# A graph network with attention and experts on one core: running key maximum beside the gathers, relation one-hots of a tile in one operation

## The diff under test

In the node stage, the key matmuls, the maximum of each tile, the maximum over tiles and its transposition are left out. The relation one-hots of a tile's nine groups are made by one VectorE operation, double-buffered by tile; the nine target one-hots stay one operation each.

In the first 49 bodies of the gather stage, the keys come out transposed (channels on the partitions). VectorE takes their negated maximum, the new running minimum of that, the gap to the old one, and copies it; ScalarE takes the exponential with that bias in two halves, and the exponential of the gap. TensorE transposes the exponentials back, ScalarE copies them, and the context of the tile goes into PSUM by itself; in the next body VectorE scales the context held in SBUF by the exponential of the gap and adds the tile's to it.

```diff
 # node stage, VectorE
-                    one_hots(c_toh[k], R, typ_t, g).then_inc(sem("ct_oh"), 1)
...
+                    dve.tensor_tensor(c_toh[s_], iota[:, 0:R].unsqueeze(1).broadcast_to([P, CPT * GRP, R]),
+                                      span(typ_t, t_ * (CPT * GRP), CPT * GRP).unsqueeze(2).broadcast_to([P, CPT * GRP, R]), ALU.is_equal).then_inc(sem("ct_toh"), 1)
...
-                    dve.wait_ge(*upto("n0_km_mm", t_ + 1))
-                    dve.tensor_reduce(at(kmax, t_), bank[6][:, 0:C].rearrange("p (k n) -> p k n", k=KC)[:, :, 0:rows_of(t_)],
-                                      AX, ALU.max).then_inc(sem("n0_km"), 1)
...
-            dve.tensor_reduce(kmax1, kmax.rearrange("p t k -> p k t"), AX, ALU.max).then_inc(sem("kmax"), 1)
-            dve.wait_ge(*upto("kmax_mm", 1))
-            dve.tensor_scalar(negmax, bank[0][0:1, 0:C], -1.0, None, ALU.mult).then_inc(sem("negmax"), 1)
 # node stage, TensorE
-                    for m in range(KC):
-                        for k in range(KC):
-                            last = mm(bank[6][:, P * m:P * m + P], w_k0[:, k, P * m:P * m + P], xnt[s_][:, P * k:P * k + P], start=k == 0, stop=k == KC - 1)
-                    last.then_inc(sem("n0_km_mm"), 1)
...
 # gather stage, VectorE, step 0
+                for k in range(KC):
+                    dve.scalar_tensor_tensor(m_ctx[:, k, :], m_ctx[:, k, :], m_keep[:, k:k + 1], bank[2 + k][:, 0:P + 1],
+                                             ALU.mult, ALU.add).then_inc(sem("m1_acc"), 1)
 # step 1
+                    dve.tensor_reduce(m_red, bank[4][:, 0:C].rearrange("p (k n) -> p k n", k=KC)[:, :, 0:r], AX, ALU.max, negate=True).then_inc(sem("m1_red"), 1)
...
+                    dve.tensor_tensor(m_low, m_old, m_red, ALU.min).then_inc(sem("m1_low"), 1)
...
+                    dve.tensor_tensor(m_gap, m_low, m_old, ALU.subtract).then_inc(sem("m1_gap"), 1)
...
+                    dve.tensor_copy(m_old, m_low).then_inc(sem("m1_old"), 1)
 # ScalarE, step 1
-                        act.activation(m_ek, bank[4][:, 0:C], ACT.Exp).then_inc(sem("m1_ek"), 1)
+                        for k in range(KC):
+                            act.activation(m_ekt[:, P * k:P * k + P], bank[4][:, P * k:P * k + P], ACT.Exp, bias=m_low[:, k:k + 1]).then_inc(sem("m1_ekt"), 1)
+                        act.activation(m_keep, m_gap, ACT.Exp).then_inc(sem("m1_ekt"), 1)
 # step 2
+                        act.activation(m_ek, bank[6][:, 0:C], ACT.Copy).then_inc(sem("m1_ek"), 1)
 # TensorE, step 0
-                    mm(bank[4][:, 0:C], ones[0:1, :], negmax, start=True, stop=False)
-                    for k in range(KC):
-                        mm(bank[4][:, 0:C], m_xnt[:, P * k:P * k + P], w_k0[:, k, :], start=False, stop=k == KC - 1)
+                    for n_ in range(KC):
+                        for k in range(KC):
+                            mm(bank[4][:, P * n_:P * n_ + P], w_k0[:, k, P * n_:P * n_ + P], m_xnt[:, P * k:P * k + P], start=k == 0, stop=k == KC - 1)
 # step 2
+                    pe.wait_ge(*upto("m1_ekt", 3 * m + 3))
...
+                    transposes(bank[6], m_ekt).then_inc(sem("m1_ekt_mm"), 1)
 # step 3 (was step 2)
                         last = mm(bank[2 + k][:, 0:P + 1], m_ek[0:r, P * k:P * k + P], m_v[0:r, (P + 1) * k:(P + 1) * (k + 1)],
-                                  start=isinstance(m, int) and m == 0, stop=is_last(m), skip_group_check=True)
+                                  start=True, stop=True)
```

More of the change, by code:

```diff
@@ L89, in build @@
         for steps in (
-                "n0_t n0_xnt n0_xn n0_var n0_rstd n0_init n0_gst n0_gag n0_gmv n0_st n0_ag n0_km n0_km_mm "
+                "n0_t n0_xnt n0_xn n0_var n0_rstd n0_init n0_gst n0_gag n0_gmv n0_st n0_ag "
                 "n0_y_mm0 n0_y_mm1 n0_y_mm2 n0_y_mm3",
-                "m1_k_mm m1_v_mm m1_ek m1_v m1_ctx_mm m1_root m1_ga m1_gate m1_hg m1_hg_t m1_hgt m2_xb m2_g_mm m2_sig m2_pr m2_prt_mm m2_prt m2_f_mm m2_out",
+                "m1_k_mm m1_v_mm m1_red m1_low m1_gap m1_old m1_ekt_mm m1_ek m1_v m1_ctx_mm m1_root m1_ga m1_gate m1_hg m1_hg_t m1_hgt m2_xb m2_g_mm m2_sig m2_pr m2_prt_mm m2_prt m2_f_mm m2_out",
                 "f1_x1 f1_st f1_ag f1_var f1_rstd f1_xn f1_t f1_xnt f1_l_mm f1_mx f1_lg f1_ex f1_sm f1_rs f1_sw "
@@ L136, in build @@
         for lane, first, count_, then_ in (
-                ("early_0", "ct_oh", 2 * NT * CPT, "s_t_mm"), ("early_1", "ct_mm", NT * CPT, "s_xt"), ("early_2", "g0_toh", NPR + 3, "s_h_mm"),
+                ("early_0", "ct_oh", NT * CPT, "s_t_mm"), ("early_1", "ct_mm", NT * CPT, "s_xt"), ("early_2", "g0_toh", NPR + 3, "s_h_mm"),
                 ("early_3", "g0_look_mm", NPR + 2, "s_h"), ("early_4", "g0_wsel", NPR + 1, "s_y_mm"), ("early_5", "g0_wgt", NPR + 1, "s_y"),
                 ("early_6", "edges_in", 48, "s_out"), ("early_7", "w0_in", 16 * 9, "w_moe_in"), ("early_8", "gate_w", 4, "s_t"),
-                ("early_9", "gate_w_mm", 2, "s_wt"), ("early_a", "gate_b", 1, "r_sel"), ("early_b", "kmax", 1, "r_pos"),
-                ("early_c", "kmax_mm", 1, "r_rank_mm"), ("early_d", "negmax", 1, "r_tiles"), ("early_e", "zerob", 1, "r_count_mm")):
+                ("early_9", "gate_w_mm", 2, "s_wt"), ("early_a", "gate_b", 1, "r_sel"), ("early_b", "kmax", 0, "r_pos"),
+                ("early_c", "kmax_mm", 0, "r_rank_mm"), ("early_d", "negmax", 0, "r_tiles"), ("early_e", "zerob", 1, "r_count_mm")):
             take_turns(lane, first, count_)
@@ L290, in build @@
         bias0_b = ar.take(C)
-        kmax = ar.take(NT * KC).rearrange("p (t k) -> p t k", k=KC)
-        kmax1 = ar.take(KC)
-        negmax = ar.take(C, FP32, 1)
         after_weights0 = ar.at
@@ L309, in build @@
         c_oh = [ar.take(GRP * P, BF16).rearrange("p (j n) -> p j n", j=GRP) for _ in range(CPT)]
-        c_toh = [ar.take(GRP * R, BF16).rearrange("p (j n) -> p j n", j=GRP) for _ in range(CPT)]
+        c_toh = [ar.take(CPT * GRP * R, BF16).rearrange("p (j n) -> p j n", n=R) for _ in range(2)]
         zerob = ar.take(512, BF16)
@@ L339, in build @@
         m_ek = ar.take(C)
+        m_ekt = ar.take(C)
+        m_ctx = ar.take(KC * (P + 1)).rearrange("p (k n) -> p k n", k=KC)
+        m_red = ar.take(KC)
+        m_low = ar.take(KC)
+        m_old = ar.take(KC)
+        m_gap = ar.take(KC)
+        m_keep = ar.take(KC)
         m_v = ar.take(2 * (P + 1))
@@ L973, in _ @@
                     if due(t_ - 1):
-                        act.wait_ge(*upto("n0_km_mm", t_ - 1))
+                        act.wait_ge(*upto("n0_y_mm3", t_ - 1))
                     if due(16 * n_):
@@ L1009, in _ @@
                     if m1 is not None and h == 1:
-                        act.wait_ge(*upto("m1_k_mm", m1 + 1))
+                        act.wait_ge(*upto("m1_gap", m1 + 1))
                         if due(m1):
-                            act.wait_ge(*upto("m1_ctx_mm", m1))
-                        act.activation(m_ek, bank[4][:, 0:C], ACT.Exp).then_inc(sem("m1_ek"), 1)
+                            act.wait_ge(*upto("m1_ekt_mm", m1))
+                        for k in range(KC):
+                            act.activation(m_ekt[:, P * k:P * k + P], bank[4][:, P * k:P * k + P], ACT.Exp, bias=m_low[:, k:k + 1]).then_inc(sem("m1_ekt"), 1)
+                        act.activation(m_keep, m_gap, ACT.Exp).then_inc(sem("m1_ekt"), 1)
                         act.wait_ge(*upto("m1_v_mm", m1 + 1))
@@ L1017, in _ @@
                             load_keys(m1 + 1)
+                    if m1 is not None and h == 2:
+                        act.wait_ge(*upto("m1_ekt_mm", m1 + 1))
+                        if due(m1):
+                            act.wait_ge(*upto("m1_ctx_mm", m1))
+                        act.activation(m_ek, bank[6][:, 0:C], ACT.Copy).then_inc(sem("m1_ek"), 1)
                     if m1 is not None and h == 3:
@@ L1371, in _ @@
                     variance("n0", xin[s_], stats[s_], mv[s_], veps[s_][:, 0:1], t_, (f"n0_in{s_}", 16 * (n_ + 1)))
+                    if due(t_ - 1):
+                        dve.wait_ge(*upto("ct_mm", CPT * (t_ - 1)))
+                    dve.tensor_tensor(c_toh[s_], iota[:, 0:R].unsqueeze(1).broadcast_to([P, CPT * GRP, R]),
+                                      span(typ_t, t_ * (CPT * GRP), CPT * GRP).unsqueeze(2).broadcast_to([P, CPT * GRP, R]), ALU.is_equal).then_inc(sem("ct_toh"), 1)
                     to_count(t_, (0, 1))
@@ L1397, in _ @@
             dve.tensor_scalar(grstd[:, :], gmv[:, :, 1], EPS, None, ALU.add).then_inc(sem("n0_gvar"), 1)
-            dve.wait_ge(*upto("n0_km", NT))
-            dve.tensor_reduce(kmax1, kmax.rearrange("p t k -> p k t"), AX, ALU.max).then_inc(sem("kmax"), 1)
-            dve.wait_ge(*upto("kmax_mm", 1))
-            dve.tensor_scalar(negmax, bank[0][0:1, 0:C], -1.0, None, ALU.mult).then_inc(sem("negmax"), 1)
             dve.wait_ge(*upto("ct_mm", NT * CPT))
@@ L1485, in gmv_at, with context_so_far @@
```

(71 more changed lines are left out.)

## The computation

```python
xn = _layernorm(x)
# graph convolution: mean per (target, relation) of the source rows, times W[relation]
seg = dst * 8 + edge_type
sums = segment_sum(xn[src], seg); cnt = segment_sum(ones, seg)
mean = (sums / maximum(cnt, 1)[:, None]).reshape(n, 8, 256)
gnn = relu(einsum('nri,rio->no', mean, W) + xn @ W_root + bias)
# mixer: linear attention, softmax of the keys over the nodes
q, k, v = split(xn @ Wqkv)
k = softmax(k, axis=nodes)
context = einsum('bnhd,bnhv->bhdv', k, v)
out = einsum('bnhd,bhdv->bnhv', q, context)
gate = sigmoid(gelu(layernorm(xn) @ Wg1 + bg1) @ Wg2 + bg2)
mix = out * gate @ Wproj + bproj
```

## Baseline

| what | value |
|---|---|
| median of three runs | 5553.94 us |
| the profiled execution: its time, its span | 5558.98 us, 5557.2 us |
| PE, DVE, ACT, POOL busy, share of the span | 73%, 48%, 28%, 62% |
| granted TensorE clock, mean | 0.884 |
| node stage: first to last start of its 512-column matmuls (L2033) | 111.1 to 610.0 us |
| first gather stage: first to last start of its lookups (L2076) | 629.2 to 2607.6 us |

### One profiled run, no edit

How to read it: one execution, slowest core, us unless ns; L and a number is a source line. 1 busy time by engine, 2 the same in 40 slices (tenths; PEclk the granted TensorE clock), 3 DMA queues, 4 the chain that set the end, 5 groups by cost and what they waited for, 6 DMA issues and landing times. The chain is left out here.

```text
span 5557.2 us, 96583 instructions
## 1 busy us (share of the span) xinstructions
PE 4077.2 (73%) x18597; PEld 2915.6 (52%) x18600; DVE 2681.1 (48%) x8840; ACT 1575.7 (28%) x3752; POOL 3419.5 (62%) x3615
## 2 busy tenths in 40 slices
PE   4999777777777777775989667677766666665388
PEld 2555455566655555554557444445544444444276
DVE  6888655556556566665974222222211111115666
ACT  0222111111100000000323444545544444442144
POOL 0111477777777777775101677777777777775566
PEclk8999889889898899987999899999888888886599
DMA  2333344555555555554215433333333333334365
GB/s 78 131 124 132 125 139 140 140 141 142 144 148 159 160 159 159 163 152 117 82 66 162 121 112 112 113 112 113 112 112 113 113 114 113 113 106 141 106 105 90
DMA packets 400009, 692.10 MB, mean 125 GB/s; under 512 B 96784, under 2 KB 276544, under 8 KB 392948
## 3 DMA queue, kind: packets, MB, share of 16 engines
q0 software_dynamic: 171648, 436.03, 28.7%
q10 hardware_dynamic: 135244, 125.67, 7.6%
q1 hardware_dynamic: 93032, 129.42, 7.3%
HBM read 559.68 MB, written 131.64 MB: 124 GB/s over the span
## 5 line engine op out<-in xcount | busy, mean ns | idle before, releaser
L2067 PE MATMUL bank<-arena 128*128 x7040 | 2047.9, 444 | 1089.5 <-SPq L512 882.4
L2067 PEld LDWEIGHTS bank<-arena 128*128 128x128 f32 x7040 | 1480.5, 219 | 1528.4 <-issue 1309.4
L679 POOL DMA_INDIRECT arena<-y_table,arena x1564 | 1492.6, 954 | 486.3 <-issue 463.1
L679 POOL DMA_INDIRECT arena<-z_table,arena x1564 | 1479.0, 946 | 492.3 <-issue 471.2
L1431 DVE TENSOR_TENSOR acc<-acc,bank 128x256 f32 x880 | 367.4, 417 | 1230.0 <-PE bank L2067 1212.6
L1117 ACT ACTIVATE arena<-iota,dl_t 128x128 f32<-128x128 f32 x1768 | 558.6, 387 | 276.3 <-PE bank L2329 274.1
L1475 DVE TENSOR_SCALAR arena<-iota,dl_t,arena 128x128 f32<-128x128 f32 x1764 | 501.2, 361 | 61.0 <-DVE arena L1470 33.2
L1121 ACT ACTIVATE arena<-arena,ones 128x512 f32<-128x512 f32 x442 | 318.9, 722 | 308.5 <-PE bank L2067 271.1
L878 POOL TENSOR_TENSOR arena<-arena,mhalf 128x1 f32<-128x1 f32 x49 | 50.2, 1025 | 515.3 <-DVE arena L1351 515.3
L2033 PE MATMUL bank<-arena 128*128 128x512 f32 x784 | 359.5, 613 | 8.4 <-issue 8.3
L1446 DVE TENSOR_SCALAR arena<-arena,node_at 128x512 bf16<-128x512 uint16 x443 | 166.2, 375 | 306.9 <-DMA arena<-dst_rows 296.4
(11 more groups left out here) (401 smaller groups left out, 5115.0 us busy)
## 6 DMA issues: line engine op xcount, KB each, us to landing
arena<-dst_rows ACTq DMA_DIRECT2D x444, 128.0 KB
y_table<-arena SPq DMA_DIRECT2D x49, 1024.0 KB, 4.3
arena<-xn_t ACTq DMA_DIRECT2D x196, 128.0 KB
arena<-y_table,arena POOLq DMA_INDIRECT x1564
arena<-z_table,arena POOLq DMA_INDIRECT x1564
arena<-xn_by_expert SPq DMA_DIRECT2D x114, 130.0 KB, 2.4
xn_t<-arena ACTq DMA_DIRECT2D x98, 128.0 KB, 2.6
slice_weights_t<-arena ACTq DMA_DIRECT2D x49, 256.0 KB, 2.0
```

Source lines behind the costliest of these rows:

```text
L679: pool.indirect_dma_start(out=ring[:, at_:at_ + C], out_offset=None, in_=table, in_offset=bass.IndirectOffsetOnAxis(ap=idx_s[:, k:k + 1], ...
L2067: last = mm(bank[h % 2][:, 0:C], lhs[:, j, :], rows_, start=j == 0, stop=j == GRP - 1)
```

## A guess before measuring

The prediction took TensorE to bound the node stage and GpSimd the gather stage. 55 us from the key matmuls and some 2 us at the stage's end, less 2 us lost in the gather stage, gave 5499 us, range 5488 to 5518.

## Timing with the edit

The kernel needs nearly the same time, 0.22% more.

The changed kernel takes 5564.56 us, the median of 15 runs (5560.43 to 5570.64), against 5553.68 us of the kernel before in the same comparison: the ratio is 1.0022, with an interval of 1.0014 to 1.003. It is slower by about 11 us, where 55 us less were forecast. The profiled executions have spans of 5563.5 and 5557.2 us, a difference of 6.3 us.

What follows compares the result with a forecast made beforehand.

Steps and rivals of the forecast that it cites:

- 55 us less were forecast: Node stage: 49 tiles times 1.1 to 1.15 us saved gives 55 us.
- That step: Node stage: taking out eight key matmuls saves TensorE 1.14 us a tile, provided VectorE gets shorter too; TensorE stays the bound.
- The prediction put this at nothing: Node stage, TensorE: the forecast has no term for a second wait before each group.
- its round would fall by about 1 us a tile: Node stage: VectorE's work falls from about 9.3 to about 8.3 us a tile, TensorE's from 9.9 to 8.7.
- Two of the prediction's terms: Node stage, VectorE: the reduction taken at 0.34 us, the large one-hot of 512 elements at 0.60 us.
- 0.35 were estimated: Node stage, VectorE: one operation of 288 elements at 0.35 us replaces nine small one-hots, 0.9 us.
- Some 2 us were forecast: End of node stage: the last maximum, its transposition and its negation give some 2 us more gain.
- it would take in the mixer's new work at almost no cost: Gather stage: it goes at GpSimd's pace and has room for the returned work; 2 us lost.
- the prediction said about 19: Gather stage: a body takes about 19 us, with room for 2.5 us more of VectorE.
- not the 2.5 that were estimated: Gather stage: the returned work adds some 2.5 us of VectorE in each of 49 bodies.
- 1 was estimated: Gather stage: the returned work adds 1 us of ScalarE in each of 49 bodies.

## Afterwards

### Why the prediction was wrong

**The main cause.** Removing the eight key matmuls of each tile was counted as 1.14 us less for TensorE, 55 us in all, because TensorE was busy for 96.6 of 100 us and so looked bound by its matmuls. That step failed. The pace between a tile's transposes and the next large matmuls is set by TensorE's own sequencer, which loads five addresses into registers (1.24 us in three tiles of four, 0.59 us in the fourth) and then issues five groups of four small count matmuls. The key matmuls ran in the shadow of that load. With them put back alone that stretch grew by 0.37 us, not 1.14, and the kernel took 5583.84 us, about 11 us more than the changed kernel. So their removal gave back 0.37 us a tile, and the new wait told below took 0.45: the stretch was 3.02 us before and 3.11 after, and the 55 us were never there. With the two register loads of a tile made into one, and nothing else changed, the kernel took 5496.84 us, 76 us less than the changed kernel by the ratios to the kernel before. The kernel before was not run with one load, so what the change would be worth there is not shown. The Trainium skill says on its page "Perfetto Trace Analysis", in "Sequencer Loop", that engine instructions are pushed into a queue while control instructions are executed by the sequencer itself. By that rule a register load delays only what is issued after it; the traces agree, since a load of 3.56 us leaves no hole where it is issued under 6.97 us of queued matmuls, and one of 1.24 us behind short ones leaves TensorE idle for 0.94 us.

**What was not counted.** One operation for the relation one-hots of nine groups looked like less work, and for VectorE it was. But TensorE then had to wait for two things before each group, and the second wait is an instruction of its own, 0.05 us with 0.04 us around it; a group cost 0.32 us of issue instead of 0.23. The prediction put this at nothing. Five groups lie behind the last register load, 0.45 us a tile, which is more than the 0.37 us that the key matmuls gave. With that wait made once a tile, and nothing else changed, the stretch was 2.58 us instead of 3.11, and the kernel took 5557.05 us, some 15 us less than the changed kernel. So the node stage gained nothing on this path: 4.4 us more over 47 tiles.

**The clock.** It was left out, with a granted clock of 0.98 in the rows read. In the profiled executions 5 of 47 tiles met a stretch at 1.2 GHz, half of full speed, before and 9 after, 6.8 us more. The number moved with each edit: 0 with one register load a tile, 16 with one wait a tile, 7 with the key matmuls put back, 0 with one load and one wait. The timed median followed where it moved most: the kernel with one wait a tile gained 26 us of issue and only some 15 us of time. What makes the clock fall more often in one pattern than in another was not isolated; its part in the change's own 11 us rests on one trace of either kernel. The mean granted clock of the whole program in the timed runs points the same way (0.879 for the changed kernel, the median of 15 runs; 0.882 for the kernel before, of 13), but does not say in which stage.

**VectorE.** That its round would fall by about 1 us a tile was right: from 120 to 500 us of the trace it was busy 281.6 us after, 327.8 before, which is 7.8 us a tile against 8.9, and it waited 80.8 us for the counts. Two of the prediction's terms are not the durations of its rows: it takes the reduction at 0.34 us and the large one-hot at 0.60, and the rows have 0.42 and 0.69; 0.34 and 0.60 are the times to the next operation's start. The one operation for the relation one-hots took 0.46 us, 0.35 were estimated. None of this bears on the outcome, since VectorE was not the bound.

**The end of the stage.** Some 2 us were forecast as gained from the last maximum, its transposition and negation; the sign was right and the size off. From the last tile's large matmuls to the first lookup it took 25.7 us before and 18.7 after, 7.0 us less. The tables that VectorE makes there from the counts no longer stand behind the last maximum: they began 9.7 us after the last tile's large matmuls before (613.19 against 603.46), and now begin with them. Most of that the prediction did not count: the last tile's key matmuls ran only behind its large ones, from 610.40 us, and the maximum and the tables behind them. The timeline of the kernel after, VectorE and then the queue that stores y_table, with its wait for the last store at the stage's end (in us: total, times, longest):

```profile
615.65 0.57 DVE L1410 COPY cnt<-bank 128x392 f32<-128x392 f32 x1 [6.55 <-PE bank L2048]
...
624.42 0.56 DVE L1422 CAST rc<-arena 128x392 bf16<-128x392 f32 x1
```

```profile
613.85 9.97 SPq L738 DMA_DIRECT2D y_table<-arena  x2
627.78 0.40 SPq L748 DMA_DIRECT2D arena<-in_mix_wq_t  x1
...
SPq L558 <- DMA y_table<-arena: 3.8, 1, 3.8
```

The tables end at 624.98 us, and the next stage starts at 627.8: the last store of y_table, issued by 623.8 us and landed at 627.7, now ends the stage. This store caps the gain at 7.0 of the 9.8 us.

**The gather stage.** That it would take in the mixer's new work at almost no cost was right: 2 us were forecast, and it went from 1978.4 to 1978.6 us (18.0 us a body, where the prediction said about 19). VectorE was busy 61.7 us more there (1223.6 against 1162.0 in 630 to 2600 us) and ScalarE 35.1 us more, while GpSimd issued its 1564 gathers at the same pace of 1.25 us. New operations of one body, VectorE alone:

```profile
1507.63 0.60 DVE L1498 SCALAR_TENSOR_TENSOR arena<-arena,bank 128x129 f32<-128x129 f32 x2
...
1513.18 0.42 DVE L1508 TENSOR_REDUCE arena<-bank 128x2 f32<-128x256 f32 x1
...
1513.63 0.21 DVE L1512 TENSOR_TENSOR arena<-arena 128x2 f32<-128x2 f32 x1
1513.88 0.16 DVE L1514 TENSOR_TENSOR arena<-arena 128x2 f32<-128x2 f32 x1
1514.08 0.17 DVE L1516 COPY arena<-arena 128x2 f32<-128x2 f32 x1
```

They add 1.3 us a body to VectorE's busy time (61.7 us over 49 bodies), not the 2.5 that were estimated, and 0.7 us to ScalarE's, where 1 was estimated. They ran in time that VectorE had free.

**The sum.** In the profiled executions, over the node stage and what follows: +4.4 us of issue between transposes and large matmuls, +6.8 us of clock, +1.1 us in the start and the first tile, which these two leave out, -7.0 us at the stage's end, and +1.1 us behind it. That is 6.3 us but for rounding. The medians are 11 us apart; the other 5 us lie within what one execution differs from another (5560.43 to 5570.64 us for the changed kernel), and no stretch is shown for them.

### What to carry to other kernels

An engine that is busy for 97% of a stage is not shown to be bound by that work: before you count a removed operation, look what its sequencer does at that place, since register loads and waits are not in the busy time and surface when the matmuls that ran beside them go. Where matmuls take their addresses from registers, load all of them in one go, where the longest run of matmuls is queued already and still at work, and wait for a shared input once and not before each group. And when small operations are merged into a large one that is waited for by itself, count the extra waits on the side that reads, not only the work saved on the side that writes.

### What the runs showed of the hardware that was not expected

- In the kernel before a register load of four values took 1.00 us and one of five 1.24 us in three tiles of four, and 0.34 and 0.59 us in the fourth. In the changed kernel the one of five took the same, but the one of four, which runs under the large matmuls, 0.96 to 2.47 us; why was not isolated. One of nine in the same place took 2.5 to 4.1 us. None of these that ran under the large matmuls left a hole.
- The wait that a profile names can be the wrong one: a hole of 0.94 us in TensorE, put down to VectorE's one-hots, was a register load, and went with it.
- The granted clock of the node stage (120 to 500 us) was 0.98 in the kernel before with TensorE busy 367.4 of 380 us, 0.97 in the changed kernel with 334.9, 0.94 with one wait a tile and 348.3, 0.98 with the key matmuls back and 356.8, 1.00 with one register load a tile and 366.4, and 1.00 with one load and one wait and 371.7. The busy time alone does not put these in order; what does was not found.
- GpSimd's operation of one column a tile, unchanged, took 1.03 us (median) in the kernel before and 0.69 us in the changed kernel. It is not that VectorE stood still more often there: with one register load and one wait a tile VectorE was busy 354.4 of 380 us, more than the 327.8 before, and the operation took 0.70 us. What VectorE does beside it did change, from single one-hots to the one operation of 288 columns. It is off the path; no run isolated why.
